# Where the last two waves of expert rows come back, when the memory weights are prepared, and where the first keys and values are made

**Profiler page.** One profiled execution on the slowest core, in us unless ns is written; L12 is line 12 of the kernel. 1 busy time (PEld: TensorE's weight loads), 2 busy tenths in 40 slices (PEclk: granted clock), 3 DMA queues, 4 the chain that ended last, 5 costly groups with the idle time before them and its releaser, 6 DMA issues. The chain is left out here.

```text
span 1839.9 us, 44867 instructions
## 1 busy us (share of the span) xinstructions
PE 1496.5 (81%) x16437; PEld 1161.5 (63%) x16437; DVE 1067.4 (58%) x2842; ACT 1050.7 (57%) x2077; POOL 544.3 (30%) x569
## 2 busy tenths in 40 slices
PE   4988849999679994377788604999997899999798
PEld 1577837777557773267677603666764378887576
DVE  4522228888777772323433573777773467666863
ACT  0722239899468883156566402677763656665484
POOL 0000003333135551673777761011110034433000
PEclk9999979999879996579899855999998999999899
DMA  5069987777211114133355410000001222111101
GB/s 198 0 143 242 237 224 204 212 205 210 79 40 30 27 28 173 42 107 97 114 147 147 115 50 17 1 1 1 1 1 29 77 69 62 57 60 36 61 24 69
DMA packets 167149, 167.41 MB, mean 91 GB/s; under 512 B 21457, under 2 KB 151009, under 8 KB 164193
## 3 DMA queue, kind: packets, MB, share of 16 engines
q1 hardware_dynamic: 158818, 148.77, 28.5%
q0 software_dynamic: 8192, 16.79, 3.2%
HBM read 88.81 MB, written 62.53 MB: 82 GB/s over the span
## 5 line engine op out<-in xcount | busy, mean ns | idle before, releaser
L663 POOL TENSOR_TENSOR core_spread<-core_top,g_delta 128x512 bf16<-128x512 bf16 x192 | 200.5, 1044 | 368.6 <-DVE core_top L721 314.4
L708 DVE TRANSPOSE_TENSOR_REDUCE core_top<-core_p_s 128x32 bf16<-128x1024 f32 x192 | 240.0, 1250 | 111.7 <-PE core_p_s L846 109.0
L755 ACT ACTIVATE core_prob<-core_p_s 128x1024 f32<-128x1024 f32 x192 | 196.7, 1025 | 105.6 <-PE core_p_s L814 101.3
L846 PEld LDWEIGHTS core_p_s<-core_qm,core_kst 64*128 64x128 f32 x3072 | 190.0, 190 | 80.5 <-issue 70.7
L846 PE MATMUL core_p_s<-core_qm,core_kst 64*128 64x128 f32 x3072 | 226.6, 288 | 11.1 <-ACT core_qm L782 8.7
L864 PE MATMUL core_p_o<-core_vb,core_prob 128*64 128x36 f32 x6144 | 216.6, 227 | 10.4 <-DVE core_on L741 9.2
L864 PEld LDWEIGHTS core_p_o<-core_vb,core_prob 128*64 128x64 f32 x6144 | 195.4, 138 | 36.4 <-issue 13.5
L772 ACT ACTIVATE core_kst<-attn_kt,g_const 128x256 f32 (+1 forms) x384 | 162.9, 498 | 15.2 <-PEq L463 12.6
L1006 POOL DMA_INDIRECT rows_to_experts<-moe_xn,moe_index x128 | 123.9, 968 | 107.2 <-issue 38.4
L1148 ACT ACTIVATE moe_act_t<-moe_p_h,moe_held 128x128 f32<-128x128 f32 x312 | 97.8, 364 | 93.2 <-PE moe_p_h L1075 93.2
L1075 PE MATMUL moe_p_h<-moe_xtb,moe_held 128*128 128x128 f32 x624 | 110.6, 304 | 45.6 <-issue 20.0
(11 more groups left out here) (221 smaller groups left out, 2783.6 us busy)
## 6 DMA issues: line engine op xcount, KB each, us to landing
bias_scratch<-bias_keep SPq DMA_DIRECT2D x64, 512.0 KB, 7.8
core_bt<-bias_scratch SPq DMA_DIRECT2D x64, 512.0 KB, 5.2
core_vb<-attn_v SPq DMA_DIRECT2D x384, 36.0 KB, 1.9
moe_xb<-rows_to_experts SPq DMA_DIRECT2D x52, 192.0 KB
rows_of_experts<-moe_yb SPq DMA_DIRECT2D x52, 192.0 KB
core_mt<-in_mask SPq DMA_DIRECT2D x64, 128.0 KB
rows_to_experts<-moe_zero SPq DMA_DIRECT2D x6, 832.0 KB, 12.4
g_x<-in_x SPq DMA_DIRECT2D x8, 512.0 KB, 7.4
```

What stands on the lines that cost most here:

```text
L663: nc.gpsimd.tensor_tensor(spread[:, par, :, :], bc(top2[:, par, :].rearrange("p (n o) -> p n o", o=1), PARTS, 16, 32), bc(g.delta[:].rearr ...
L708: v.tensor_reduce(top[:, par, :], p_s[:, slot, :, :].rearrange("p g (n c) -> p (g n) c", c=32), AX.X, ALU.max, apply_transpose=True).then_ ...
L755: nc.scalar.activation(prob[:, par, :, :, :, :, :].rearrange("p g b h r i -> p (g b h r i)"), p_s[:, ph % SLOTS, :, :].rearrange("p g c -> ...
L846: last = mm(p_s[:, slot, half, at:at + 2 * SEQ], kst[rows, gs, 2 * sub + b, jh, :], qm[rows, gs, 2 * sub + b, :], start=not mask and at == ...
```

**Starting point.**

| what | before |
|---|---|
| median of three runs | 1839.13 us |
| profiled execution, its own time | 1841.76 us |
| its span in the trace | 1839.9 us |
| TensorE busy | 1496.5 us (81%) |
| VectorE busy | 1067.4 us (58%) |
| ScalarE busy | 1050.7 us (57%) |
| GpSimd busy | 544.3 us (30%) |
| mean granted TensorE clock | 0.908 of full |

**Reference program.**

```python
x = x + _L0_attn_ref(_layernorm(x), ...)        # 16 heads of 8, with a bias by relative place
x = x + _L0_xattn_ref(_layernorm(x), ctx, ctx)
x = x + _L0_ffn_ref(_layernorm(x), ...)         # 8 experts, each row goes to its best two
x = x + _L1_attn_ref(_layernorm(x), ...)        # the memory layer
x = x + _L1_xattn_ref(_layernorm(x), ctx, ctx, mask, ...)
x = x + _L1_ffn_ref(_layernorm(x), ...)

# in _L0_attn_ref
q, k, v = heads(x @ Wq), heads(x @ Wk), heads(x @ Wv)
scores = einsum('bhid,bhjd->bhij', q, k) / sqrt(dh) + rel_bias(q)
# in _L0_ffn_ref: out = sum over the two chosen experts of weight * y_e(x)
# in _L1_attn_ref
omega = x @ W_omega.T + b_omega
phi = cumsum(omega * exp(log_scale) / sqrt(position))
cm = x * cos(phi), x * sin(phi);  mem = cumsum(cm) / position
context = concat(cm, mem turned back by phi)
h = gelu(layernorm(context) * gamma + beta) @ W1 + b1) @ W2 + b2
```

**Modification.** Three parts. The numbers 64 * 2 of transfers and all sums of the layers stay.

1. Fetches of waves 2 and 3 and their additions to x are done inside the memory stage: GpSimd fetches wave 2 whole before its first chunk, and wave 3 in four parts at steps -1 to 2; VectorE adds in steps 0 to 6. The norm of rows of waves 0 and 1 is made at the end of the expert stage, that of waves 2 and 3 in the memory stage at steps 3 and 7, and the norm stage between is gone. Wave 1 is added to x between the blocks of wave 3, wave 0 between those of wave 2. The memory weights are loaded and prepared in the expert stage ahead of the first block.
2. There are three buffers for dispatched rows, so that dispatch 2 no longer waits for the blocks of wave 0. They are cleared in the first projection stage, from one row of zeros.
3. The first projection stage makes queries only and keeps the turned rows; the bias stage makes keys and values, one chunk for each eight groups of its own work.

```diff
@@ project_block, first use
+                    for rows in g.xs_dram:
+                        sp.dma_start(rows.rearrange("(p r) d -> p r d", p=PARTS),
+                            bc(g.zero[:].rearrange("p (o d) -> p o d", o=1), PARTS, BLOCKS, D)
+                            ).then_inc(g.s_cleared, 16)
+                        elif by_place:
+                            nc.scalar.copy(g.kt[:, bass.ts(n, CTOK)], p_t[:, 1 - par, :]).then_inc(s_src, 1)
-                        nc.tensor.matmul(p_q[:, par, :], w[:, 0, :], src[:, par, :],
+                        nc.tensor.matmul(p_q[:, par, :], w[:, 0, :],
+                                         g.kt[:, bass.ts(k, CTOK)] if by_place else src[:, par, :],
                                          start=True, stop=True).then_inc(s_proj, 1)
+                        if by_place:
+                            return
@@ bias_block: TensorE, ScalarE, VectorE
+                        if q % 8 == 3:
+                            c = q // 8
+                            n = 2 * h + c
...
+                            rows = g.kt[:, n * CTOK:(n + 1) * CTOK]
+                            nc.tensor.matmul(p_k[:, c, :], w[:, 0, :], rows, start=True, stop=True)
+                            nc.tensor.matmul(p_v[:, c, :], w[:, 1, :], rows, start=True, stop=True
+                                             ).then_inc(s_kv, 1)
+                        if q % 8 == 6:
...
+                            nc.scalar.copy(g.kt[:, bass.ts(n, CTOK)], p_k[:, q // 8, :]).then_inc(s_kept, 1)
+                        if q % 8 == 5:
...
+                            nc.vector.transpose(
+                                g.v2[:, bass.ts(n, CSEQ), :, :, 0:DH].rearrange("p b h r d -> p (b h) r d"),
+                                p_v[:, q // 8, :]).then_inc(s_turned, 1)
@@ experts_block, GpSimd
-                    if w >= 2:
+                    if w >= 3:
                         for n in range(3):
-                            pool.wait_ge(s_ld[n], landed((w - 1) * groups, n))
+                            pool.wait_ge(s_ld[n], landed((w - 2) * groups, n))
                 dispatch(2)
-                fetch(0)
+                fetch_wait(pool, g, 0)
+                fetch(nc, g, 0, range(WTILES))
                 dispatch(3)
-                for w in range(1, WAVES):
-                    fetch(w)
+                fetch_wait(pool, g, 1)
+                fetch(nc, g, 1, range(WTILES))
@@ experts_block, VectorE
+                prepare(nc, dve, g, s_memory, s_rate, s_prep, s_w1g, s_wsums, p_y[:, 0, 0:2],
+                        p_x[:, 0, 0:2 * D], p_h[:, 0, 0:2 * D])
                 hold(0)
                 hold(1)
...
-                    if w == WAVES - 1 and b >= BLOCKS - 16 and b % 4 == 3:
-                        combine(0, (b - (BLOCKS - 16)) // 4)
-                for w in range(1, WAVES):
-                    for q in range(PER_CHUNK):
-                        combine(w, q)
+                    if w == 2 and b >= BLOCKS - 16 and b % 4 == 3:
+                        combine(nc, dve, g, s_acc, s_stat, 0, (b - (BLOCKS - 16)) // 4)
+                    if w == 3 and b >= BLOCKS - 20 and b % 5 == 4:
+                        combine(nc, dve, g, s_acc, s_stat, 1, (b - (BLOCKS - 20)) // 5)
+                dve.wait_ge(s_stat, 2 * WTILES)
+                part = slice(0, 2 * WTILES)
+                moments(v, dve, g, half, sq, var, s_v, s_var, part)
@@ memory_block, GpSimd
-                pool.wait_ge(S["weights_in"], 16 * len(loads))
+                fetch_wait(pool, g, 2)
+                fetch(nc, g, 2, range(WTILES))
+                fetch_wait(pool, g, 3)
                 for k in STEPS:
+                    if -1 <= k < 3:
+                        fetch(nc, g, 3, range(4 * (k + 1), 4 * (k + 2)))
                     n = k + 1
@@ memory_block, ScalarE
                     if inside(n, CHUNKS):
+                        if n >= 8 and n % 4 == 0:
+                            act.wait_ge(S["offset"], n // 4 - 1)
                         need(act, S["xs"], n - 3)
@@ memory_block, VectorE, at the end of a step
+        ADDED = ((2, 0, 0), (2, 1, 1), (2, 2, 2), (2, 3, 2), (3, 0, 3), (3, 1, 4), (3, 2, 5), (3, 3, 6))
+                    for w, q, at in ADDED:
+                        if k == at:
+                            combine(nc, dve, g, S["added"], S["rows_stat"], w, q, 2)
@@ program
-            norm_block(nc, g, "norm3")
-            memory_block(nc, g, io)
+                memory_block(nc, g)
```

More of the change, by code:

```diff
@@ L323, in project_block @@
             p_q = m.ps("p_q", [PARTS, 2, CTOK])
+        if wk is not None and not by_place:
             p_k = m.ps("p_k", [PARTS, 2, CTOK])
@@ L343, in _ @@
                     return
-                for n, name in enumerate((wq, wk)):
+                for n, name in enumerate((wq,) if by_place else (wq, wk)):
                     sp.dma_start(w[:, n, :], io[name]).then_inc(s_w, 16)
-                for hh in range(4):
+                for hh in range(0 if by_place else 4):
                     sp.dma_start(
@@ L456, in bias_block @@
         p_b = m.ps("p_b", [PARTS, 4, GROUP, BATCH])
+        w = m.sb("w", [PARTS, 2, D])
+        p_k = m.ps("p_k", [PARTS, 2, CTOK])
+        p_v = m.ps("p_v", [PARTS, 2, CTOK])
+        s_w, s_kv, s_kept, s_turned = (m.sem(n) for n in (
+            "weights_in", "keys_values_done", "keys_kept", "values_turned"))
         s_bias, s_keep_act, s_keep_dve = (m.sem(n) for n in (
@@ L470, in _ @@
                 table(0)
+                sp.dma_start(w[:, 0, :], io["a0_wk"]).then_inc(s_w, 16)
+                for hh in range(4):
+                    sp.dma_start(
+                        w[:, 1, 32 * hh:32 * hh + 32].rearrange("p (r d) -> p r d", d=DH),
+                        io["a0_wv"].rearrange("p (r h d) -> h p r d", h=4, d=DH)[hh]).then_inc(s_w, 16)
                 table(1)
@@ L894, in norm_chunk, with fetch_wait, fetch @@
                                 g.rstd[:, bass.ts(t, 1)], ALU.subtract, ALU.mult).then_inc(sem, 1)
+def fetch_wait(pool, g, w):
+    groups = BLOCKS // GROUP
+    for n in range(3):
+        pool.wait_ge(g.s_st[n], 16 * (((w + 1) * groups - n + 2) // 3))
+def fetch(nc, g, w, tiles):
+    for t in tiles:
+        for j in range(2):
+            nc.gpsimd.indirect_dma_start(
+                g.yg[:, w % 2, t, j, :], None, g.ys_dram[w],
+                bass.IndirectOffsetOnAxis(ap=g.index[:, w, j, t:t + 1], axis=0)
+                ).then_inc(g.s_back[w][t // PER_CHUNK], 16)
@@ new lines, in combine @@
+def combine(nc, dve, g, s_acc, s_stat, w, q, first=0):
+    v = nc.vector
+    dve.wait_ge(g.s_back[w][q], 16 * 2 * PER_CHUNK)
+    for j in range(2):
+        for u in range(PER_CHUNK):
+            t = q * PER_CHUNK + u
+            row = g.x[:, w * WTILES + t, :]
+            last = v.scalar_tensor_tensor(row, g.yg[:, w % 2, t, j, :], g.share[:, w, j, t:t + 1],
+                                          row, ALU.mult, ALU.add)
+        last.then_inc(s_acc, 1)
+        dve.wait_ge(s_acc, 2 * ((w - first) * PER_CHUNK + q) + j + 1)
+    for u in range(PER_CHUNK):
+        t = w * WTILES + q * PER_CHUNK + u
+        v.bn_stats(g.stat[:, t, :], g.x[:, t, :]).then_inc(s_stat, 1)
@@ new lines, with __init__ @@
+class MemoryWeights:
+    def __init__(self, m):
+        self.wo, self.wop, self.tab = (m.sb(n, [PARTS, D]) for n in ("wo", "wop", "tab"))
+        self.lsc, self.bom = m.sb("lsc", [PARTS, 1]), m.sb("bom", [PARTS, 1])
+        self.rate, self.shift = m.sb("rate", [PARTS, 1]), m.sb("shift", [PARTS, 1])
+        self.spun = m.sb("spun", [PARTS, 2, D])
+        self.gamma, self.beta = m.sb("gamma", [PARTS, 4]), m.sb("beta", [PARTS, 4])
+        self.w1 = m.sb("w1", [PARTS, 4, 2 * D])
+        self.w1g = m.sb("w1g", [PARTS, 4, 2 * D])
+        self.wmean = m.sb("wmean", [PARTS, 2 * D])
+        self.b1, self.h0 = m.sb("b1", [PARTS, 2]), m.sb("h0", [PARTS, 2])
+        self.w2 = m.sb("w2", [PARTS, 2, D])
+        self.b2 = m.sb("b2", [PARTS, D])
+        self.loads = ((self.wo, "mem_wo"), (self.lsc, "mem_ls"), (self.bom, "mem_bo"),
+                      (self.gamma, "mem_gamma"), (self.beta, "mem_beta"), (self.w1, "mem_w1"),
+                      (self.b1, "mem_b1"), (self.w2, "mem_w2"), (self.b2, "mem_b2"))
@@ new lines, in prepare @@
+def prepare(nc, dve, g, s_memory, s_rate, s_prep, s_w1g, s_wsums, p_b, p_m, p_c):
+    v, a = nc.vector, g.memory
+    ident = g.const[:, C_ID:C_ID + 128]
+    reach = g.const[:, C_REACH:C_REACH + 1]
+    dve.wait_ge(s_memory, 16 * len(a.loads))
+    for f in range(4):
+        v.tensor_scalar(a.w1g[:, f, :], a.w1[:, f, :], a.gamma[:, f:f + 1], None, ALU.mult
+                        ).then_inc(s_w1g, 1)
+    dve.wait_ge(s_rate, 1)
+    v.tensor_tensor(a.shift[:], a.bom[:], a.rate[:], ALU.mult).then_inc(s_prep, 1)
+    v.tensor_scalar(a.spun[:, 0, :], ident, a.rate[:], None, ALU.mult).then_inc(s_prep, 1)
+    dve.wait_ge(s_prep, 1)
```

(45 more changed lines are left out.)

171 lines of the change are left out of this document (80 added, 91 removed).

**Effect.** Faster: a run takes 2.3% less time than it did.

| what | before | after |
|---|---|---|
| median of eight runs, taken together | 1841.25 us | 1799.41 us |
| ratio to the kernel before | | 0.9769, 95% interval 0.9754 to 0.9784 |
| profiled execution, its own time | 1841.76 us | 1800.08 us |
| its span | 1839.9 us | 1798.3 us |
| mean granted TensorE clock | 0.908 | 0.915 |

The kernel is 41.8 us faster. The two spans differ by 41.6 us, and the starts of single instructions in the two timelines cut them into stretches. Behind the first mark, all marks are the same instruction in both kernels.

The account below looks back on a forecast made before the run. The largest hole, TensorE idle for 60.83 us between experts and memory stage, was the main target. Sum: 1839 - 61 + 16 + 7 + 4 - 16 + 9 - 2 = 1796 us, range 1776 to 1815.

Parts of the forecast that it names:

- The hole: Between experts and memory stage: preparation moves under the first dispatch, so the memory pipeline starts at about 1066; 61 us gained.
- GpSimd's hold on the first chunks: Memory stage start: fetches delay GpSimd's two additions, and ScalarE's fifth chunk comes at about 53 us, not 36; 16 us lost.
- VectorE's additions in the memory stage: Memory stage: eight quarter additions of 3.2 us nearly fit beside VectorE's 38.17 us busy in 50; 7 us lost.
- Additions between expert blocks: Expert stage: four more additions between the expert blocks cost 4 us.
- The rival: Expert blocks: additions mostly hidden, 14.6 us lost to transfers beside block loads; moving additions behind gives 1808 us; no chance given.
- Projection and bias stage: Projection without keys and values, bound by ScalarE's three copies, gains 16 us; the bias stage taking them loses 9 us.
- Clearing and third buffer: Clearing of buffers for dispatched rows moves to a stretch with idle queues; 2 us gained.
- The strongest way to a slower kernel: Fetches delay every early memory step, TensorE's clock stays low, keys and values add 33 us: about 1850 us; slower 0.04.

**Why the prediction was right.**

The kernel was forecast at 1796 us and took 1799.4. The main cause of the gain is the hole between the expert and the memory stage, in which TensorE stood idle: from the last expert rows to the first normed tile of the memory stage it shrank from 71.1 to 2.6 us. Of these 68.5 us, 29.5 were given back in the memory stage and 12.7 in the expert stage, and the projection stage gave another 21.1. With all fetches and additions put back into the expert stage the kernel took 1814.3 us, 14.9 more, and with keys and values put back into the projection stage 1817.6, 18.2 more: these are the net worths of the two main parts.

**The hole: 61 us forecast, 68.5 measured.** The mechanism was right: the last fetches on GpSimd, the last addition, the norm stage, nine loads and 10.4 us of preparation stood one behind the other with TensorE idle. The size was too small, because some 10 us had been left for a short norm and a stage boundary, and the two took 2.6. The preparation went wholly into the wait for the first dispatched rows: router and first dispatch together took 72.8 us against 72.5. The kernel with all fetches and additions put back into the expert stage, but with the preparation in the dispatch and no norm stage, had a hole of 50.9 us; so 20.2 us of the hole were preparation, loads and norm, and 48.3 the returns.

**GpSimd's hold on the first chunks: 16 us forecast, 14.3 measured.** The step said that GpSimd would reach the first chunk's additions about 53 us into the memory stage, behind 40 fetches of 1.26 us, and that ScalarE's fifth chunk would wait for them, where it had come at some 36. It did: the second addition ended 53.6 us into the stage, and ScalarE waited 14.48 us for it and TensorE 13.89. Without the change the fifth chunk came at 39.3 us and not at 36, so the shift is 14.3 us. With the 32 fetches of wave 2 made ahead, while GpSimd is idle among the last expert blocks, the first result came those 14.3 us earlier, and the kernel took 1782.8 us, 16.6 less. The granted clock in the stage's first part fell from 0.76 of full (54 us, the kernel before) to 0.70 (73 us), and was 0.75 (59 us) with the fetches ahead, so it went along with the wait; its own share was not measured. The profile's row of a fetch shows the issue only: the last one in the kernel before ended at 1098.96, and VectorE's addition, which waits for its data, began at 1100.50. The Trainium skill says so too: in "Perfetto Trace Analysis", under "DMA Instruction — SWDGE (GPSIMD)", the profiler's end of such a transfer is the end of descriptor generation and not of the move. The trace agrees, with 1.5 us between the two.

**VectorE's additions in the memory stage: 7 us forecast, 7.4 to 13.5 measured.** With VectorE busy for 38.17 us in 50, eight additions of 3.2 us were taken to nearly fit. With the additions left out and the fetches kept, the kernel took 1789.8 us, 9.6 less (7.4 by the ratios to the kernel before). In the trace, one addition stands ahead of the first result and cost 4.1 us there (69.1 in place of 73.2), and seven stand behind it and cost 9.4 (222.6 in place of 232.0, and 221.9 before the change), most of it where three of them and a norm fall into 50 us. So the additions fitted less well than thought, up to half of their 25.6 us coming through.

**Additions between expert blocks: 4 us forecast, 12.7 measured. This is the term that was most mis-sized.** It took them for mostly hidden, as VectorE is busy for 109 us in the 271 of the expert blocks. But VectorE stands in the chain of each block: it takes the rows out of a PSUM of two buffers and copies the weights for a later one. TensorE's waits for these copies went from 6.9 us, two waits, to 15.6, five. With the four additions of wave 1 put behind the last block, the blocks took 12.7 us less, the hole 12.6 us more, and the kernel the same (1801.0 us). So an addition of 3.1 us between blocks costs all of its 3.1 us. In the kernel before, the four were free: they stood behind the last block, from 1056.26 us on, beside the 40 us of last fetches for which all had to wait anyway. The rival, that earlier dispatches and fetches take transfers from the block loads, fell with it, since these stayed.

**Projection and bias stage: -16 and +9 forecast, -21.1 and +0.6 measured.** That ScalarE's three copies bind the projection without keys and values was right, and they pack closer than assumed: the forecast amounts to a stage of 41 us, it took 36.2, and ScalarE is busy for 17.00 of the last 17 us. The 33 us of TensorE were taken to overrun the bias stage's idle 28.4 us by 9. TensorE's idle time fell from 28.4 to 4.2 us there, and the stage hardly grew, as ScalarE and VectorE had waited mostly for its 33.5 MB of output before (67.0 and 53.5 us, now 34.7 and 33.8; DMA share 0.87 before and 0.88 after). With keys and values put back the kernel took 1817.6 us, 18.2 more, and the bias stage 2.1 less. Traces of this stage differ by 1.6 us with the same work, so keys and values cost it some 0.6 to 3.6 us, and not 9.

**Clearing and third buffer: 2 us gained forecast, nothing found.** With keys and values back in the projection, and the clearing beside them, the stage took 56.6 us against 57.3 before the change, so it is free there; but it cost nothing in the expert stage either, for the first dispatch came as late as ever, 30.9 us into the stage against 30.8. With two buffers in place of three the kernel took 1800.3 us. TensorE never waited for the second or third dispatch: its only wait for dispatched rows is the first, 26.6 us before the change and 16.1 after.

That the sum came out within 4 us is partly luck, for the terms that were off cancel: hole and projection and bias stages gave 21 us more than forecast (7.5 + 5.1 + 8.4 in the table), and expert blocks, memory stage and the rest took 22.4 us more (10.4 + 3.4 + 3.1 + 2.3 + 3.8 - 0.6). The strongest way to a slower kernel did not come to pass: the fetches held one step for 14.48 us and not each, and keys and values did not add their 33 us to the bias stage.

**What to carry to other kernels.**

When a stage ends in a chain that only one side engine works on, moving that chain into the next stage pays only for what the next stage can start without it: look up which of its steps wait for the same side engine, and in what order it comes to them. Here 16.6 us more lay in fetching one part earlier, while that engine was idle.

An engine's low busy share is no room for extra work if it stands in the chain of every block: here work put there cost its full time, as it did behind the loop. Extra work fits almost for nothing where the engine waits for something slower than itself, as TensorE did for the bias stage's output. And before work is taken out of a chain, look at what it stood beside: wave 1's additions were free in the hole that the change removed. Putting them, and the additions of wave 2, somewhere free again was not tried.

**What the runs showed of the hardware that was not expected.**

VectorE's additions stretched where GpSimd's additions ran beside them. In the changed kernel's timeline, the same eight operations twice:

```profile
1128.74 4.69 DVE L969 SCALAR_TENSOR_TENSOR g_x<-experts_yg,experts_share,g_x 128x128 f32<-128x128 f32 x8
...
1128.89 1.27 POOL L1640 TENSOR_TENSOR mem_plus<-mem_xn,experts_b 128x512 f32<-128x512 f32 x1
...
1130.24 1.27 POOL L1644 TENSOR_TENSOR mem_xs<-mem_plus,g_x 128x512 f32<-128x512 f32 x1
...
1151.59 2.30 DVE L969 SCALAR_TENSOR_TENSOR g_x<-experts_yg,experts_share,g_x 128x128 f32<-128x128 f32 x8
```

With GpSimd's two additions inside they took 4.69 us, alone 2.30; the difference of 2.39 is nearly the 2.54 us of GpSimd's two. In the single records, the first two of VectorE's eight took 1.59 and 1.42 us, each beside one of GpSimd's, and the other six 0.34 to 0.40. With wave 2 fetched ahead, which puts GpSimd's additions elsewhere, the same eight took 2.31 us. The Trainium skill has this in "SBUF — State Buffer", in the row on running both engines in "Summary: rules for kernel authors": with two SBUF inputs on VectorE and a GpSimd instruction that reads SBUF, the second one to issue waits for the first. The trace agrees with that size; which of the two came first it does not tell, as the records start 0.15 and 0.01 us apart. GpSimd's issuing of fetches did not stretch them: with three fetches beside them, at 1109.86, the eight took 2.31 us.

The last two layers, which the change doesn't touch, take 440.5 to 440.9 us in the six kernels with fetches in the memory stage, and 437.1 and 437.3 in the two without. Most of it shows where the last layer begins, here the 20 us around the end of the attention before it and the next 10, and then the stretch of half clock alone. The kernel before:

```profile
1687.33:1707.33 20.00, 12.38 (x220) 9.99 (x216) 10.96 (x38) 5.75 (x8) 3.40 (x4) 0.97 0.03 8
1707.33:1717.33 10.00, 5.00 (x13) 3.02 (x14) 9.26 (x56) 3.20 (x5) 0.00 (x0) 0.55 0.79 268
...
1706.10:1716.30 10.20, 3.97 (x11) 2.56 (x12) 9.14 (x50) 2.30 (x3) 0.00 (x0) 0.50 0.73 245
```

The changed kernel, as long after the start of its projection:

```profile
1641.90:1661.90 20.00, 14.84 (x231) 11.95 (x229) 10.17 (x35) 5.65 (x7) 4.36 (x4) 0.84 0.04 9
1661.90:1671.90 10.00, 2.41 (x9) 1.96 (x10) 8.83 (x46) 1.81 (x4) 0.00 (x0) 0.50 0.62 218
...
1655.50:1676.00 20.50, 9.70 (x26) 6.05 (x27) 15.50 (x85) 5.95 (x8) 0.00 (x0) 0.50 0.37 134
```

The granted clock is the figure before the DMA share. In the kernel before it fell to its lower level, 0.50 of full (1.2 GHz in place of 2.4), at 1706.1 us, 3.7 us after the attention's last product, and stayed there for 10.2 us. In the changed kernel it fell at 1655.5, 3.9 us before that product ended, and stayed there for 20.5 us. TensorE's pauses in the last 15 us of the attention, the longest 1.2 us, were the same in both. All six kernels with the longer last layers show the 20.5 us, and the two others 10.2. TensorE is busy for 9.70 us at half clock in place of 3.97; at full clock the 5.7 us more would take half, so an estimate from these rows is that some 2.9 of the 3.8 us come from it. Why the clock falls earlier with the fetches in the memory stage was not tried and stays open.
